# New order tables for the parts of the five engines' programs

**Trace summary.** One profiled execution on the slowest core, in us unless ns is written; L12 is line 12 of the kernel. 1 busy time (PEld: TensorE's weight loads), 2 busy tenths in 40 slices (PEclk: granted clock), 3 DMA queues, 4 the chain that ended last, 5 costly groups with the idle time before them and its releaser, 6 DMA issues.

```text
span 794.0 us, 27294 instructions; the slowest of 8 cores (781.3 to 794.0 us)
## 1 busy us (share of the span) xinstructions
PE 699.6 (88%) x11270; PEld 618.2 (78%) x11270; DVE 648.6 (82%) x1700; ACT 608.8 (77%) x1531; POOL 175.4 (22%) x136
## 2 busy tenths in 40 slices
PE   3457789899999999999999999999999999889677
PEld 3445668788888888888889888988888988778467
DVE  4878776798989898989899989998998998755545
ACT  0344688798989898989989998999998999567131
POOL 1003131314141313232323232322222222010100
PEclk9867778999999999999999999999999999799979
DMA  7120313131313131313132312222222221012930
GB/s 179 54 66 14 107 29 108 30 103 32 105 29 110 27 110 27 110 26 111 26 85 52 104 33 82 57 71 66 76 62 61 77 69 29 15 28 55 264 90 7
DMA packets 112076, 55.26 MB, mean 70 GB/s; under 512 B 81712, under 2 KB 105648, under 8 KB 109904
## 3 DMA queue, kind: packets, MB, share of 16 engines
q1 hardware_dynamic: 111952, 53.51, 25.2%
HBM read 49.03 MB, written 4.46 MB: 67 GB/s over the span
## 4 chain that ended last, share of the span: by engine, by line
DVE 32%; PE 32%; DMA 11%; issue 9%; SPq 8%; ACT 8%; POOL 0%; DVEq 0%; ACTq 0%
DVE cacc L1234 6%; DMA block_inverses<-xg 6%; PE bank L560 5%; DVE pg L1268 4%; SPq L455 4%; DVE xg L1271 4%; PE bank L754 4%; PE bank L570 4%; DVE rr L1308 3%; DVE st L1322 3%; DMA xd<-block_inverses 3%; PE bank L629 3%; PE bank L747 3%; ACT km L951 3%; PE bank L811 3%
## 5 line engine op out<-in xcount | busy, mean ns | idle before, releaser
L1234 DVE SCALAR_TENSOR_TENSOR cacc<-xpad,cw,cacc 128x1024 f32<-128x1024 f32 x96 | 130.3, 1358 | 2.3 <-ACT cacc L886 1.9
L1432 POOL TENSOR_TENSOR am<-am,lt 128x1024 f32<-128x1024 f32 x32 | 77.6, 2426 | 148.2 <-DVE lt L1109 82.9
L906 ACT ACTIVATE am<-bank,sj 128x128 f32<-128x128 f32 x256 | 71.1, 432 | 28.4 <-PE bank L629 16.2
L754 PE MATMUL bank<-st,kT 128*128 128x128 f32 x448 | 77.2, 295 | 15.0 <-DVE st L1322 11.4
L754 PEld LDWEIGHTS bank<-st,kT 128*128 128x128 f32 x448 | 62.8, 192 | 27.9 <-DVE st L1322 20.2
L1308 DVE SCALAR_TENSOR_TENSOR rr<-bank,tab,vp 128x128 f32<-128x128 f32 x224 | 67.4, 341 | 15.1 <-PE bank L754 14.9
L1109 DVE TENSOR_TENSOR_SCAN lt<-lt,cst 128x512 f32<-128x512 f32 x64 | 74.7, 1207 | 4.4 <-DMA lt<-decays 4.4
L885 ACT ACTIVATE xpad<-bank 128x512 f32<-128x512 f32 x96 | 59.8, 623 | 22.3 <-PE bank L560 20.5
L560 PE MATMUL bank<-h_hi,w_hi 128*128 128x512 f32 x192 | 72.1, 458 | 5.0 <-POOL w_lo L1424 3.3
L951 ACT ACTIVATE km<-bank,wl 128x128 f32<-128x128 f32 x224 | 62.7, 417 | 10.0 <-PE bank L671 9.9
L886 ACT ACTIVATE cacc<-bank,cw 128x512 f32<-128x512 f32 x96 | 68.2, 711 | 0.0
(11 more groups left out here) (218 smaller groups left out, 1688.2 us busy)
## 6 DMA issues: line engine op xcount, KB each, us to landing
lt<-decays SPq DMA_DIRECT2D x16, 1024.0 KB, 5.2
wq<-in_L_attn_W_qkvz SPq DMA_DIRECT2D x16, 768.0 KB, 7.5
wo<-in_L_attn_W_out SPq DMA_DIRECT2D x16, 256.0 KB, 2.8
diagonal_blocks<-am SPq DMA_DIRECT2D x128, 16.0 KB, 1.7
nt<-diagonal_blocks SPq DMA_DIRECT2D x16, 128.0 KB, 2.1
block_inverses<-xg SPq DMA_DIRECT2D x16, 128.0 KB, 4.1
xd<-block_inverses SPq DMA_DIRECT2D x128, 16.0 KB, 2.1
am<-in_L_ffn_we SPq DMA_DIRECT2D x2, 1024.0 KB, 9.9
```

What stands on the lines that cost most here:

```text
L754: PE.matmul(STEP[h][:, 0:C], keys[:, c, :], st[:, h, :], start=True, stop=True).then_inc(ks_full.sem, 1)
L906: last = A(am[n % 2][:, NC * h + c, :], b[:, C * i:C * (i + 1)], ACT.Copy, scale=sj[:, h, c:c + 1])
L1234: V.scalar_tensor_tensor(out=cacc[1 + h][:, :], in0=xpad[1 + h][:, j:j + T], scalar=taps[:, 2 + h, j:j + 1], in1=cacc[1 + h][:, :], op0=AL ...
L1432: P.tensor_tensor(own, own, decay, ALU.mult).then_inc(am_ready.sem, 1)
```

**Starting point.**

| | us |
|---|---|
| time, median of 2 runs (799.74 to 800.98) | 800.36 |
| the profiled execution's own time | 795.82 |
| its span, slowest core (cores 781.3 to 794.0) | 794.0 |
| busy: PE / PEld / DVE / ACT / POOL | 699.6 / 618.2 / 648.6 / 608.8 / 175.4 |

**Computes.**

```python
qkvz = hidden_states @ W_qkvz                      # per key head: q, k, v0, v1, z0, z1
conv = _silu(sum(xp[:, j:j + Tv, :] * conv_w[:, j] for j in range(4)))
...
def step(S, inp):
    q_t, k_t, v_t, a_t, b_t = inp
    S = S * a_t[..., None, None]
    err = jnp.einsum('bhkv,bhk->bhv', S, k_t)
    v_new = (v_t - err) * b_t[..., None]
    S = S + k_t[..., None] * v_new[..., None, :]
    return (S, jnp.einsum('bhkv,bhk->bhv', S, q_t))
...
og = o * _silu(z)
og = og * jax.lax.rsqrt(jnp.mean(og * og, axis=-1, keepdims=True) + EPS) * norm_weight
return og.reshape(Bv, Tv, VDIM) @ W_out
```

```python
x = x + ga * _L0_attn_ref(h, ...)
h = _layernorm(x, axis=-1) * (1 + cb) + sb
x = x + gb * _L0_ffn_ref(h, ...)
```

**Patch.** The five tables get new slots. No instruction, buffer or semaphore changes; what changes is the order in which each engine takes its parts, where the sorted keys of the new tables differ from those of the old. The tables of GpSimd and SyncE are shown in full, the others cut.

```diff
--- before.py
+++ after.py
@@ -52,68 +52,74 @@
 PE_SLOTS = {
-    "gate_rows": (-232,), "decays_turned": (-66,), "products_turned": (78,), "k": (49, 57), "v0": (65, 71),
-    "nk": (95,), "kk": (103, 116), "v1": (121, 133), "qz": (142,), "kq": (159,), "vt": (175, 178, 178, 181),
-    "y0": (210, 211), "kt": (204, 239), "u0": (230, 230), "y1": (231, 247), "u1": (245, 254), "z0": (252,),
-    "zt": (263,), "t1": (280,), "g": (269, 280, 288, 289), "xo": (298,), "gr": (297, 314, 330, 335, 344, 359, 365),
-    "ks": (307, 318, 333, 339, 351, 362, 369), "qs": (377,), "pu": (377,), "ot": (394,), "wo": (436,),
-    "k@0": (-7, -1), "v0@0": (38, 92), "nk@0": (98,), "kk@0": (103, 107), "v1@0": (118, 119), "qz@0": (125,),
-    "kq@0": (165,), "vt@0": (174, 179, 182, 187), "y0@0": (218, 222), "kt@0": (216, 239), "u0@0": (219, 235),
-    ...
-    "g@15": (275, 282, 285, 291), "xo@15": (312,), "gr@15": (292, 317, 340, 349, 362, 383, 395),
-    "ks@15": (303, 319, 346, 357, 364, 384, 398), "qs@15": (417,), "pu@15": (444,), "ot@15": (502,),
-    ...
+    "gate_rows": (-773,), "decays_turned": (-239,), "products_turned": (-146.5,), "k": (53, 58), "v0": (69, 72.5),
+    "nk": (94.5,), "kk": (105, 109.5), "v1": (123, 136), "qz": (146.5,), "kq": (165,), "vt": (174, 177, 177.5, 182),
+    "y0": (207, 209.5), "kt": (200.5, 242.5), "u0": (226.5, 229.5), "y1": (235, 251), "u1": (251.5, 261.5),
+    "z0": (259.5,), "zt": (267,), "t1": (279.5,), "g": (270, 279.5, 288.5, 290), "xo": (298.5,),
+    "gr": (298, 307.5, 326, 340.5, 350.5, 361.5, 368.5), "ks": (305.5, 321.5, 333, 343, 352, 364.5, 370),
+    "qs": (376.5,), "pu": (377,), "ot": (393,), "wo": (436.5,), "k@0": (-602, -453.5), "v0@0": (-299, -208),
+    "nk@0": (-141,), "kk@0": (-36, -35), "v1@0": (13.5, 24), "qz@0": (47,), "kq@0": (85.5,),
+    ...
+    "xo@15": (463.5,), "gr@15": (291, 307, 312, 346, 360.5, 399, 457.5),
+    "ks@15": (304.5, 311.5, 328, 357.5, 368.5, 436.5, 484.5), "qs@15": (575.5,), "pu@15": (622,),
+    ...
 }
 ACT_SLOTS = {
-    "exps": (-30,), "decay": (15,), "round": (32,), "k": (52, 59), "v0": (67, 84), "k_silu": (92,),
-    "k_square": (92,), "kk": (104, 105, 114, 116), "v1": (123, 133), "qz": (137,), "q_silu": (145,),
-    ...
-    "round@0": (3,), "k@0": (49, 66), "v0@0": (76, 94), "k_silu@0": (100,), "k_square@0": (100,),
-    ...
+    "exps": (-482,), "decay": (-205,), "round": (29,), "k": (47.5, 67), "v0": (73, 78.5), "k_silu": (92.5,),
+    "k_square": (94.5,), "kk": (110.5, 111.5, 113, 113), "v1": (115, 128.5), "qz": (132,), "q_silu": (143.5,),
+    ...
+    "squares": (395.5,), "ogt": (416.5,), "round@0": (-385,), "k@0": (-227, -224), "v0@0": (-213.5, -85.5),
+    "k_silu@0": (-160,), "k_square@0": (-89,), "kk@0": (-47.5, -1, 30.5, 32.5), "v1@0": (80, 83.5), "qz@0": (117,),
+    ...
 }
 DVE_SLOTS = {
-    "gates": (-254,), "residual_gates": (13,), "softplus": (-99, -57, 9), "beta": (-203,), "products": (61,),
-    "tables": (121,), "k_conv": (74, 77, 80), "nk": (92, 96, 98), "decays": (83, 83, 86, 101), "wl": (162,),
-    "v0_conv": (98, 110, 117), "v1_conv": (130, 142, 162), "q_conv": (136, 141, 144), "kq": (155,),
-    "substitute": (145, 154, 163), "turn": (191, 200), "y0": (202, 209), "u0": (213, 215), "turn_again": (214, 217),
-    "st": (294, 302, 313, 320, 334, 355, 363), "r": (301, 309, 316, 330, 348, 358, 373), "o1": (381,), "o2": (381,),
-    "acc": (428,), "k_conv@0": (66, 66, 81), "nk@0": (99, 102, 103), "decays@0": (83, 98, 104, 105), "wl@0": (153,),
-    ...
+    "gates": (-593.5,), "residual_gates": (-166.5,), "softplus": (-344, -298.5, -255), "beta": (-487.5,),
+    "products": (-122,), "tables": (84,), "k_conv": (71.5, 73, 73), "nk": (89, 94.5, 96),
+    "decays": (79.5, 82.5, 83, 102), "wl": (112,), "v0_conv": (83, 110.5, 113.5), "v1_conv": (133, 146.5, 162.5),
+    "q_conv": (143.5, 146.5, 152), "kq": (166.5,), "substitute": (154.5, 158.5, 168.5), "turn": (192, 192.5),
+    "y0": (206.5, 207), "u0": (212.5, 218), "turn_again": (219, 222),
+    "st": (286.5, 305.5, 311.5, 323.5, 339.5, 356.5, 367), "r": (298.5, 308.5, 322, 329, 351, 362, 370.5),
+    "o1": (375,), "o2": (377.5,), "acc": (427.5,), "k_conv@0": (-113, -103, 18.5), "nk@0": (38, 42.5, 66),
+    ...
 }
 POOL_SLOTS = {
-    "split": (156,), "triangle": (226, 235), "roots": (263,), "scale": (470,), "split@0": (111,),
-    "triangle@0": (182, 195), "roots@0": (273,), "scale@0": (465,), "split@15": (156,), "triangle@15": (185, 246),
-    "roots@15": (249,), "scale@15": (448,),
+    "split": (202,), "triangle": (290, 299), "roots": (305.5,), "scale": (541.5,), "split@0": (-634,),
+    "triangle@0": (-495.5, -469.5), "roots@0": (375.5,), "scale@0": (562,), "split@15": (204.5,),
+    "triangle@15": (279, 327), "roots@15": (339,), "scale@15": (966,),
 }
 SP_SLOTS = {
-    "weights": (-34,), "decays": (56,), "gather": (105,), "blocks_in": (129,), "out_weights": (184,),
-    "blocks_out": (171,), "scatter": (172,), "weights@0": (-55,), "decays@0": (99,), "gather@0": (104,),
-    "blocks_in@0": (107,), "out_weights@0": (209,), "blocks_out@0": (159,), "scatter@0": (196,),
-    "weights@15": (-61,), "decays@15": (62,), "gather@15": (130,), "blocks_in@15": (133,), "out_weights@15": (199,),
-    "blocks_out@15": (154,), "scatter@15": (268,),
+    "weights": (41.5,), "decays": (101.5,), "gather": (142.5,), "blocks_in": (173,), "out_weights": (236,),
+    "blocks_out": (223,), "scatter": (235.5,), "weights@0": (-458.5,), "decays@0": (-486.5,), "gather@0": (68,),
+    "blocks_in@0": (175.5,), "out_weights@0": (284.5,), "blocks_out@0": (228,), "scatter@0": (241,),
+    "weights@15": (-22.5,), "decays@15": (127.5,), "gather@15": (136.5,), "blocks_in@15": (236.5,),
+    "out_weights@15": (149.5,), "blocks_out@15": (257,), "scatter@15": (1170,),
 }
```

**Outcome.** Run time went up by 3.6%.

| | us |
|---|---|
| time before, median of 10 runs | 799.41 |
| time with the new tables, median of 12 runs | 828.53 |
| ratio | 1.0363, 95% interval 1.0335 to 1.0390 |
| profiled execution and its span, slowest core (cores 814.1 to 825.2) | 827.01 / 825.2 |
| busy: PE / PEld / DVE / ACT / POOL | 721.6 / 633.3 / 686.7 / 616.2 / 193.1 |

The kernel became 3.6% slower. Source lines of the new kernel stand 6 further down than before: L1234 is now L1240. GpSimd's new table sorts to the same order as its old one; those of the other four engines do not.

A forecast was written before the change was run, and what follows sets the result against it. The prediction took TensorE and VectorE together to bound the steady stage (38.2 and 35.9 us busy per 40 us). Its sum was 800.4 - 10 (steady wait) - 4 (start) = 786 us, range 770 to 802.

The forecast's parts named there:

- the steady cycle is also the same: GpSimd's part in the steady stage: its cycle stays as it was, with no term in the sum.
- The wait at the turn of the inverses: VectorE's steady wait at the turn of the scattered inverses, 26.2 us, nearly goes; 40% counted, a gain of 10 us.
- The ceiling by TensorE's busy time: Steady stage: TensorE is busy 38.2 of 40 us, so at most about 1.8 us a head pair can be had.
- The 4 us at the start: Start: three projections of pair 0, about 8 us, move ahead of TensorE's 13.7 us wait for decays; half counted, 4 us.
- The end, forecast as unchanged: From the last state of pair 14 to the expert weights and the mixture: order kept, 0 us.
- The named way to the slow side: Late weights and a key norm ahead of the turn: 1.2 us in each of 15 pairs, 818 us; slower had chance 0.07.

**Why the prediction was wrong.**

It forecast 786 us, a gain of 10 us in the steady stage and 4 us at the start; measured were 828.5 us, 3.6% slower. The steady stage became 37.2 us longer on the slowest core.

- **Main cause of the outcome.** The new tables place VectorE operations with two SBUF inputs into the time in which GpSimd multiplies two SBUF tensors (two products per pair, 2.4 us each alone), and right ahead of the sums that TensorE and ScalarE wait for. The key scales, 128x16, went from 0.18 to 1.8 us and the convolution taps from a mean of 1.36 to 1.53 us. With GpSimd's product replaced by writes of zero that kept it occupied even longer, the new order took 795.65 us against 795.48 for the kernel before; with a single write it took 796.16 us, and the old order with the same replacement 796.19. "SBUF — State Buffer" in the Trainium skill, section "Who interferes with whom", says that a VectorE instruction with two SBUF inputs contends with a GpSimd instruction that reads SBUF, and not with one that only writes it; both halves agree with the traces.
- **How much of the loss that is.** By the median over the eight cores a steady pair took 40.1 us before, 42.7 with the new tables and 40.7 with the new tables and the products left out. So the contention and what follows from it are 2.0 of the 2.6 us a pair. The other 0.6 us, 7 us over twelve pairs, belong to the new order itself; in the total they are hidden by an end that is 7 us shorter (123.6 against 130.7 us, both without the products). Which part of the order costs them was not isolated.
- **The step that failed: an overlap put at nothing.** The prediction closed GpSimd's part with "the steady cycle is also the same" and gave VectorE's parts the durations that they had in the old order (a tap at 1.3 us). GpSimd's own order is indeed the same; what VectorE does beside it is not. A new order changes which operations run beside each other, and the duration of some depends on that: the term put at 0 measured 2.0 us a steady pair, 24 us over twelve. Putting only the key scales back into their old place took the time to 814.2 us, 1.6% above before instead of 3.6%, though the taps then waited more (mean 1.70 us).
- **The wait at the turn of the inverses: it went, but its worth was wrong.** Forecast were the wait to nearly go and 40% of its 26.2 us, 10 us, to shorten the steady stage. The first half held: the wait became 3.3 us, and with SyncE's table alone in the old kernel the store of the inverses landed in 1.9 us instead of 4.1 (3.1 with all new tables) and the wait fell to 11.7 us. The second half did not: in that run a steady pair took 40.1 us as before. The time fell by 1.07%, 8.6 us, near the forecast 10, but that is luck: what became shorter is the start, and by less (first turn of pair 2 at 173.8 us against 178.3, median over the cores). In the new order without the products no wait at the turn is left at all, and a steady pair is 0.6 us longer than before. So VectorE's wait was not what set the length of a steady pair.
- **The ceiling by TensorE's busy time.** The statement that only 1.8 us a pair could be won said nothing on what could be lost. When the sums come late, TensorE waits 1.6 us in a row. In 8 of the 12 steady pairs of the slowest core its granted clock falls to half for some 3 to 7 us, in six of them behind this wait. On that core pairs at full clock took 41.75 us, those at a mean clock of 0.92 took 44.6, and before 40.1. So about 1.65 us a pair of the loss (41.75 - 40.1) come without the clock, and the rest of the 3.1 us a pair, 1.45 us, in the pairs with the lower clock. That the wait brings the lower clock is seen in the traces (it fell behind six of seven such waits; with the key scales put back none is left in the steady pairs, and their clock is 0.98 to 1.00), but no run changed the clock alone.
- **The 4 us at the start.** TensorE's wait for the decays fell from 13.7 to 3.4 us, and by the median over the cores the first turn of pair 0 came 5.3 us earlier (93.3 against 98.6 us), as the term says. But it did not last: pair 2's turn came at 180.0 us against 178.3. The term was a loss of 1.7 us (0.6 on the slowest cores) instead of a gain of 4. What took the lead away was not isolated.
- **The end, forecast as unchanged because its order is kept,** was 6.6 us shorter from pair 14's turn on (median over the cores 4.5 us). The order is kept for VectorE and GpSimd, not for the others: TensorE has pair 15's "g" and "xo" and pair 14's output projection in other places. The gain lies between the turns of pairs 14 and 15 (38.3 us at a granted clock of 1.00 against 46.5 at 0.85 on the slowest cores), and every run with the new tables has an end that is shorter than before. No run isolated which of the moved parts makes it.
- **The named way to the slow side** was weights landing too late for the rounding, and VectorE waiting for a key norm ahead of the turn, 1.2 us a pair in all. The weights were not late (TensorE waited 2.3 us for their split, 3.3 before). The second half did happen, at half the size: VectorE stood idle 12.1 us in all ahead of the key norm (7.8 of them in 12 pairs, 0.65 us each), against 4.8 us before. It does so without the products too (13.0 us), so it may be part of the 0.6 us a pair that stay; the main loss came another way.
- **What stays open.** Moving two taps out of the products' time as well gave 816.3 us, no better than the key scales alone: the taps' mean was back at 1.38 us, but VectorE then idled 31.3 us for state products (12.7 without the move). Where the 14 us above the old kernel come from in that order was not separated further.

**What to carry to other kernels.**

A table of durations taken from one order is valid for another only where operations do not share a resource: before reordering, mark VectorE operations with two SBUF inputs and the GpSimd operations that read SBUF, and keep the first out of the other's time wherever a third engine waits for what follows. In a profile of a pure reordering, compare the mean duration of each group first; a longer mean of the same shape points to the cause more directly than the waits, which only show who paid. Apply the parts of a reordering singly, and then read from the trace in which stage the time changed: here SyncE's table alone took away more than half of the wait that it was meant for and gained 1.07%, but the gain lay at the start and not where the wait was. And where two kernels end level, compare their stages before calling them equal.

**What the runs showed of the hardware.**

- A VectorE multiplication of 128x16 took 1.81 us when issued during a GpSimd product and ended with it (404.60 against 404.55 us), 0.17 us when it fell 0.35 us ahead of one. The wait is inside the instruction's recorded duration, so VectorE looks busy, and no list of waits shows it. It goes both ways: the GpSimd product that was issued while a VectorE tap was under way took 3.20 us, the one ahead of it, which had begun before the tap, 2.39 us.
- GpSimd writes of 0.95 us each, up to three in a row and almost without a break, left a VectorE tap (128x1024, two SBUF inputs) at 1.28 us and the same multiplication at 0.17 us. A GpSimd operation of 1.82 us with two SBUF inputs, in the same trace, stretched a tap to 1.97 us.
- Half clock for about 7 us followed a single wait of TensorE of 1.58 us with few matmuls around it (0.69 us busy of 2). An equal wait in another pair (to 405.0 us) was followed by some 3 us at half clock, and one of seven by none. In the old order, whose list of waits has no such wait of TensorE, the clock stayed at 1.00 from pair 2 to pair 14.
- A store of 128 KB landed in 1.9 us (median) when the weights went out behind it and in 4.1 us when they went out ahead of it. With all new tables the weights went out behind it too and it landed in 3.1 us; there it was issued 3.2 us behind the 1 MB of decays (380.94 to 384.11 us), in the run with 1.9 us it was 4.4 us (360.90 to 365.30).
